# The sorted gating logits of a mixture of experts, in PSUM instead of SBUF

## Chip, cores and metric

The kernel runs on all 8 cores of one Trainium2 chip, each core on its own 4 of the 32 clips, with no traffic between the cores. The metric is the device time of the slowest core, in microseconds. Every time here is from one profiled execution or from the timed runs in the table below.

## What is computed

The reference is a small audio tower of three stages over x of 32 clips x 750 samples x 64 channels. First, a depthwise convolution of stride 2 (375 tokens per clip), a normalization over the clip and a PReLU. Second, a two-direction state-space block on the layer-normed tokens, added to them. Third, and this is where the change lies, a mixture of 8 experts on the layer-normed result, added to it:

```python
logits = xf @ gate_w + gate_b
probs = softmax(logits)
top2_vals, top2_idx = top_k(probs, 2)
cw = zeros((N, E)).at[arange(N)[:, None], top2_idx].add(top2_vals)
# for every expert: acc += cw[:, e, None] * (gelu(xf @ W1[e] + b1[e]) @ W2[e] + b2[e])
```

So per token the two largest of 8 probabilities are kept as weights and the other six become zero. All experts are computed for all tokens.

## The kernel before

**The main loop.** A core treats its 4 clips in 2 directions as 8 units (`UNITS`), each in 4 groups of 32 channels (`DG`), which gives 32 steps (`STEPS`). A step is a state scan over 375 tokens for 32 channels x 16 states, laid out as 128 partitions x 4 x 375. In each step:

- TensorE spreads delta*u of 32 channels over the partitions into `ps_du` (`replicate_du`, L742 to L749, through the helper `mm` at L550, so that every matmul of the kernel carries L550). It uses two buffers by turns, so the matmul for step s waits until the products of step s-2 are all taken (L748).
- VectorE multiplies it with B in two halves into the PSUM tile `ps_b` (L1128, "the drive"), then scans it in two halves into `states` (L1144). It waits for the decays (L1133) and, at a unit's first step, for the copies of B and C (`bcrep`, L1119).
- ScalarE makes the decays (L919) four steps ahead, and runs the other activations.
- GpSimd multiplies the states of the step with C (L1218), 128x1500 in and out of SBUF, as soon as both scans are done. It also has a few 128x750 operations for coming units (L1192 to L1210) and the sums over experts (L1187).
- TensorE adds up the weighted states of a unit ("sum", L751 to L761), and VectorE gates them (`gate`, L1153).
- SyncE issues all transfers in a fixed order, among them `bcrep` (L518) and `drep` (L506), the latter being the input of the decays.

**The order beside the loop is written out by hand.** Tables `BEFORE`, `BESIDE` and `AFTER` (L86 to L203) say for each engine which jobs of the first, second and third stage come at which step. The jobs of TensorE ("hid", "exp", "logit", "sum" and so on) write three PSUM banks `ps_job` in rotation. "warm" jobs are matmuls on a constant tile (`filler`) that nobody reads. VectorE has four places in each step: after the first half of the drive (0), after the second half (1), after the first half of the scan (2) and after the second (3).

**Gating.** Per clip it is 13 VectorE operations on 125 partitions x 24 elements (3 tokens x 8 experts) or less: `gating_op`, L1066 to L1102. Operation 0 adds the bias (L1075). Operations 1 to 3 (`max`, L1080) sort the 8 logits of each token downwards into the tile `ordered`. Operation 4 (L1083) subtracts the largest, `ordered[:, :, 0:1]`, from the logits; ScalarE takes the exponent of it (L897). Operation 5 (L1086) overwrites places 2 to 7 of `ordered` with a constant. Operations 6 to 8 (L1089, each two instructions, MATCH_VALUE_LOAD and MATCH_REPLACE8) mark the two largest. Operation 9 (L1093) forms the weights from `others` and `probs`; 10 to 12 (L1095, L1098, L1101) divide by the sum, which is kept in `of_token`, the last three columns of `ps_b`. All of them count on one semaphore, and most wait for the one before.

`GATING_AT` (L206), with two operations in each place, puts the gating of clip 0 in places 45 to 52, of clip 1 in 78 to 87, of clip 2 in 109 to 116. For clip 1, operation 4 is the first thing after the first half of step 20's drive, and operation 9 comes after the first half of step 21's scan. Clip 3 is gated after the loop (`AFTER`).

**Where tiles lie.** `logits`, `probs`, `below_first`, `others` and `ordered` are SBUF tiles of 125x3x8. `ps_b` has 128 x 1536 columns in three banks, of which the drive uses columns 0 to 1499. For the last clip TensorE writes expert outputs to `ps_b`, 384 columns from the start of each bank (L735), those of the third bank only after its gating is done (L732).

Of the kernel before, what the change touches and what calls it, by code (L numbers as in the profile page):

```python
# [28 lines left out]
T = TOKENS  # L29
# [6 lines left out]
DG, NG = DIN // ND, NSTATE // NN  # L36
# [3 lines left out]
EXPERTS, HID = 8, 128  # L40
CHUNKS, CT = 3, 125
# [271 lines left out]
def build(nc, d, out, bc_dram, dl_dram):  # L313
    with ExitStack() as ctx:
        def sb(name, shape):
            return ctx.enter_context(nc.sbuf_tensor(name, shape, F32))

        def ps(name, shape):
            return ctx.enter_context(nc.psum_tensor(name, shape, F32))

        def sem(name):
            return ctx.enter_context(nc.semaphore(name))
# [32 lines left out]
        hidden = sb("hidden", [P, EXPERTS, T])  # L355

        w["b_rep"] = hidden[:].rearrange("p e t -> p (e t)")[:, 0:NG * P].rearrange("p (g m) -> p g m", g=NG)
        logits, probs, below_first, others, ordered = (
            sb(n, [CT, CHUNKS, EXPERTS]) for n in ("logits", "probs", "below_first", "others", "ordered"))
        weight = sb("weight", [CT, CLIPS, CHUNKS, EXPERTS])  # L360
        weight_t = sb("weight_t", [CHUNKS * EXPERTS, CT])
        prod = x_or_prod[0:CT].rearrange("p (e c n) -> p e c n", e=EXPERTS, c=CHUNKS)
# [4 lines left out]
        ps_b = ps("ps_b", [P, 3 * 512])  # L367
        ps_job = ps("ps_job", [P, BANKS, 512])

        of_token = ps_b[0:CT, 3 * 512 - CHUNKS:3 * 512]  # L370

        loaded = {n: sem("in_" + n) for n in SHAPES}
        x_in = [sem(f"x_in{q}") for q in range(PAIRS)]
# [881 lines left out]
```

## Time and profile before

| quantity | value |
|---|---|
| time, median of 3 runs | 271.19 us (271.06 to 283.11) |
| time of the profiled execution | 271.27 us |
| span of its slowest core (core 1) | 269.5 us |
| spans of the 8 cores | 262.9 to 269.5 us |
| busy share on core 1: PE / DVE / ACT / POOL | 87% / 77% / 59% / 54% |
| mean granted TensorE clock by core | 0.843 to 0.900 |

The span is the time from the first to the last instruction of a core. The device time of the profiled execution is 1.77 us more than the longest span. PE is TensorE, DVE VectorE, ACT ScalarE, POOL GpSimd, SP SyncE, and PEclk is the clock that TensorE was granted, as a share of 2.4 GHz. Busy PE includes the warm matmuls.

### The profile page before, as it was taken

What the parts mean: (1) busy time and instruction counts of PE and PEld (TensorE: products, weight loads), DVE (VectorE), ACT (ScalarE), POOL (GpSimd) and SP (SyncE); (2) the same over time, 40 slices, a digit from 0 to 9 for tenths busy, and PEclk for the clock granted to TensorE, in tenths of its full rate; (3) what the DMA queues carried; (4) which work ended last, traced back from release to release, by engine and by line L of the source; (5) the groups of instructions that cost most, each with busy time, mean ns of one, the idle gap of its engine ahead of it and who ended that gap; (6) DMA issues with size and microseconds to landing.
All of it is one profiled execution on the core that took longest, in us unless ns stands there. A gap on an engine that the chain in (4) does not pass through costs nothing.

```text
span 269.5 us, 3085 instructions; the slowest of 8 cores (262.9 to 269.5 us)
## 1 busy us (share of the span) xinstructions
PE 234.1 (87%) x930; PEld 129.0 (48%) x930; DVE 208.3 (77%) x284; ACT 159.0 (59%) x286; POOL 145.4 (54%) x66
## 2 busy tenths in 40 slices
PE   4499787767899958999999769999989999979993
PEld 0224233313344433586544424688334488526793
DVE  0672888999899979999868899999799999111304
ACT  2137599889977998449527972695365530036500
POOL 0400004489996788948938975654985557500000
PEclk9569999999999985999559677995797995597955
DMA  6700055904494910598092029911910000000000
GB/s 120 230 0 0 0 129 119 230 0 136 100 208 86 213 29 0 143 197 175 6 187 56 0 72 207 212 25 17 211 30 4 0 2 0 0 14 0 2 0 14
DMA packets 15870, 21.39 MB, mean 79 GB/s; under 512 B 2018, under 2 KB 14734, under 8 KB 15854
## 3 DMA queue, kind: packets, MB, share of 16 engines
q1 hardware_dynamic: 15710, 21.17, 36.5%
q8 instruction: 8, 0.13, 0.2%
q14 instruction: 8, 0.07, 0.1%
q10 hardware_dynamic: 144, 0.03, 0.1%
HBM read 19.27 MB, written 1.92 MB: 79 GB/s over the span
## 4 chain that ended last, share of the span: by engine, by line
PE 54%; DVE 19%; issue 12%; ACT 7%; POOL 4%; DMA 2%; DVEq 0%; POOLq 0%; ACTq 0%
PE ps_job L550 39%; PE ps_du L550 11%; DVE states L1144 6%; DVE ps_b L1128 5%; PE ps_b L550 3%; ACT dec L865 3%; DMA x_or_prod<-in_x 2%; DVE h L949 2%; POOL states L1218 1%; DVE below_first L1083 1%; ACT L780 1%; POOL du L1210 1%; POOL series L1192 1%; DVE eun L1015 1%; POOL delta L1196 1%
## 5 line engine op out<-in xcount | busy, mean ns | idle before, releaser
L1218 POOL TENSOR_TENSOR states<-states,bcrep 128x1500 f32<-128x1500 f32 (+1 forms) x32 | 106.1, 3323 | 60.1 <-DVE states L1144 32.7
L1144 DVE TENSOR_TENSOR_SCAN states<-dec,ps_b 128x750 f32<-128x750 f32 x64 | 107.1, 1701 | 1.6 <-PE ps_job L550 1.3
L1128 DVE TENSOR_TENSOR ps_b<-ps_du,bcrep 128x750 f32<-128x750 f32 x64 | 57.6, 935 | 1.8 <-PE ps_du L550 1.4
L919 ACT ACTIVATE dec<-drep,decay 128x374 f32<-128x374 f32 x96 | 49.0, 594 | 9.1 <-DVE states L1144 7.5
L550 PE MATMUL ps_job<-eun,w_w 128*128 128x375 f32 x64 | 30.6, 615 | 2.6 <-DVE eun L1015 1.8
L550 PE MATMUL ps_du<-filler 128*32 128x384 f32 x48 | 25.2, 634 | 7.9 <-DVE ps_b L1128 6.6
L786 ACT ACTIVATE hidden<-ps_job,w_cols 128x375 f32<-128x375 f32 x32 | 17.9, 573 | 23.2 <-PE ps_job L550 22.4
L550 PE MATMUL ps_du<-du,w_sel_d 128*128 128x375 f32 x64 | 29.7, 557 | 1.0 <-POOL du L1210 0.6
L780 ACT ACT_TABLE_LOAD x22 | 28.2, 1283 | 3.0 <-DMA drep<-delta_scratch 1.9
L550 PEld LDWEIGHTS ps_job<-w_w,hidden 128*125 128x125 f32 x144 | 26.4, 266 | 2.0 <-issue 1.0
L550 PE MATMUL ps_job<-w_w,hidden 128*125 128x64 f32 x144 | 26.4, 343 | 0.0
L550 PE MATMUL ps_job<-states,w_sum_n 128*32 128x375 f32 x256 | 24.4, 527 | 1.2 <-POOL states L1218 1.2
L550 PEld LDWEIGHTS ps_job<-eun,w_w 128*128 128x128 f32 x64 | 14.2, 241 | 16.9 <-issue 11.3
L550 PEld LDWEIGHTS ps_du<-du,w_sel_d 128*128 128x128 f32 x64 | 12.4, 216 | 13.4 <-issue 9.4
L865 ACT ACTIVATE dec<-ps_job,decay 128x374 f32<-128x374 f32 x32 | 15.4, 568 | 3.3 <-PE ps_job L550 3.3
L550 PEld LDWEIGHTS ps_job<-states,w_sum_n 128*32 128x32 f32 x256 | 8.1, 120 | 17.5 <-issue 15.7
L885 ACT ACTIVATE sq<-ps_job 128x375 f32<-128x375 f32 x4 | 1.9, 482 | 21.6 <-PE ps_job L550 21.6
L550 PEld LDWEIGHTS ps_du<-filler 128*32 128x32 f32 x48 | 4.4, 124 | 18.7 <-DVE ps_b L1128 9.8
L1187 POOL TENSOR_TENSOR x_or_prod<-x_or_prod 125x768 f32<-125x768 f32 (+2 forms) x9 | 10.6, 1180 | 4.8 <-DVE x_or_prod L1030 4.3
L1153 DVE TENSOR_TENSOR sz<-ps_job,sz 128x375 f32<-128x375 f32 x8 | 4.3, 540 | 10.3 <-PE ps_job L550 10.3
L550 PE MATMUL ps_job<-un,w_conv_rep 128*128 128x375 f32 x32 | 11.2, 488 | 0.3 <-DVE un L982 0.3
L1192 POOL TENSOR_TENSOR series<-exp_part,series 128x750 f32<-128x750 f32 x3 | 5.4, 1808 | 10.4 <-ACT series L844 10.4
(126 smaller groups left out, 294.8 us busy)
## 6 DMA issues: line engine op xcount, KB each, us to landing
bcrep<-bc_scratch SPq DMA_DIRECT2D x28, 375.0 KB, 8.2
drep<-delta_scratch SPq DMA_DIRECT2D x24, 187.5 KB, 8.6
delta_scratch<-delta SPq DMA_DIRECT2D x3, 375.0 KB, 2.4
x_or_prod<-in_x SPq DMA_DIRECT2D x2, 375.0 KB, 6.2
bcrep<-bc_scratch SPq DMA_DIRECT2D x4, 187.5 KB, 4.1
w_w<-in_w SPq DMA_DIRECT2D x1, 512.0 KB, 9.1
out<-result SPq DMA_DIRECT2D x4, 93.8 KB
bc_scratch<-bc SPq DMA_DIRECT2D x3, 93.8 KB, 1.8
```

What stands on the lines that cost most here:

```text
L550: return pe.matmul(*args, skip_group_check=True, **kw)
L780: act.preload_act_table_set(name)
L786: act.activation(to, bank(job)[0:rows, 0:columns], func, **kw).then_inc(taken(job), 1)
L865: ins = act.activation(dec[:, n % DEC_SLOTS, k * T + 1:k * T + T], bank(entry)[:, seg(r)], ACT.Exp, scale=decay[:, 1, at:at + 1])
L919: ins = act.activation(dec[:, step % DEC_SLOTS, k * T + 1:k * T + T], drep[:, n % 2, g, seg(r)], ACT.Exp, scale=decay[:, 1, at:at + 1])
L949: v.scalar_tensor_tensor(h[:, n], x[:, n, parity, at:at + T], col("tok_w", tap), h[:, n], ALU.mult, ALU.add).then_inc(tap_added[n], 1)
L1128: v.tensor_tensor(ps_b[:, part].rearrange("p (a b) -> p a b", b=T), ps_du[:, step % 2, 0:T].unsqueeze(1).to_broadcast([P, NG // 2, T]), bc ...
L1144: v.tensor_tensor_scan(states[:, step % ST_SLOTS].rearrange(flat)[:, part][:, order], dec[:, step % DEC_SLOTS, r + i * half:r + i * half + ...
L1153: v.tensor_tensor(sz[:, n], bank(("sum", n))[:, 0:T], sz[:, n], ALU.mult).then_inc(taken(("sum", n)), 1)
L1187: g.tensor_tensor(prod[:, 0:half], prod[:, 0:half], prod[:, half:2 * half], ALU.add).then_inc(gathered, 1)
L1192: g.tensor_tensor(series[:, at], exp_part[:, at], series[:, at], ALU.subtract).then_inc(series_ready, 1)
L1218: g.tensor_tensor(states[:, step % ST_SLOTS, part], states[:, step % ST_SLOTS, part], bcrep[:, n % 2, 1, part], ALU.mult)\
```

## The change

The tile `ordered` is no longer an SBUF tile of its own. It is a view of 24 columns of `ps_b`, 1501 to 1524, on 125 partitions. They lie in the third bank, after the 1500 columns of the drive and before `of_token` (1533 to 1535). No operation, order, wait or other tile is changed; the operations that write or read `ordered` (L1080, L1083, L1086 and L1089) do so in PSUM.

```diff
-        logits, probs, below_first, others, ordered = (
-            sb(n, [CT, CHUNKS, EXPERTS]) for n in ("logits", "probs", "below_first", "others", "ordered"))
+        logits, probs, below_first, others = (
+            sb(n, [CT, CHUNKS, EXPERTS]) for n in ("logits", "probs", "below_first", "others"))
...
         of_token = ps_b[0:CT, 3 * 512 - CHUNKS:3 * 512]
+        ordered = ps_b[0:CT, NG * T + 1:NG * T + 1 + CHUNKS * EXPERTS].rearrange("p (a b) -> p a b", a=CHUNKS)
```

## Rows read from the trace of the kernel before

**Rows 1.** Spans and clocks of the cores: span, then mean granted clock.
```profile
core 1: 269.5 us, clock 0.843
...
core 3: 263.5 us, clock 0.878
...
core 6: 267.1 us, clock 0.874
```

**Rows 2.** Chain of waits that ended last: start us, us, what.
```profile
156.84 2.88 DVE below_first L1083
159.79 0.94 DVE ps_b L1128
160.76 2.49 PE ps_du L550 x4
...
178.46 15.04 PE ps_job L550 x78
```

**Rows 3.** Line 1083: duration ns min/median/max, on cores 1, 2 and 6.
```profile
L1083 DVE TENSOR_TENSOR below_first<-logits,ordered x4: 156/182/2975, 104.6 to 248.6; 125x24 f32<-125x24 f32 x4
...
L1083 DVE TENSOR_TENSOR below_first<-logits,ordered x4: 156/170/2940, 103.3 to 246.0; 125x24 f32<-125x24 f32 x4
...
L1083 DVE TENSOR_TENSOR below_first<-logits,ordered x4: 157/172/3145, 104.1 to 246.2; 125x24 f32<-125x24 f32 x4
```

**Rows 4.** Timeline of VectorE, core 1: start us, us, line, operation, [idle before <-releaser].
```profile
110.27 0.85 DVE L1093 SCALAR_TENSOR_TENSOR weight<-others,probs 125x24 f32<-125x24 f32 x1
...
112.19 0.18 DVE L1101 TENSOR_TENSOR weight<-weight,ps_b 125x24 f32<-125x24 f32 x1
...
155.90 0.95 DVE L1128 TENSOR_TENSOR ps_b<-ps_du,bcrep 128x750 f32<-128x750 f32 x1
156.75 2.98 DVE L1083 TENSOR_TENSOR below_first<-logits,ordered 125x24 f32<-125x24 f32 x1
159.79 0.92 DVE L1128 TENSOR_TENSOR ps_b<-ps_du,bcrep 128x750 f32<-128x750 f32 x1
...
169.98 0.55 DVE L1153 TENSOR_TENSOR sz<-ps_job,sz 128x375 f32<-128x375 f32 x1 [0.36 <-PE ps_job L550]
...
181.96 1.79 DVE L1128 TENSOR_TENSOR ps_b<-ps_du,bcrep 128x750 f32<-128x750 f32 x2
...
211.37 0.16 DVE L1093 SCALAR_TENSOR_TENSOR weight<-others,probs 125x24 f32<-125x24 f32 x1
```

**Rows 5.** Timeline of GpSimd, core 1.
```profile
107.72 6.73 POOL L1218 TENSOR_TENSOR states<-states,bcrep 128x1500 f32<-128x1500 f32 x2
...
156.34 3.35 POOL L1218 TENSOR_TENSOR states<-states,bcrep 128x1500 f32<-128x1500 f32 x1
164.49 3.38 POOL L1218 TENSOR_TENSOR states<-states,bcrep 128x1500 f32<-128x1500 f32 x1 [4.80 <-DVE states L1144]
...
211.59 3.39 POOL L1218 TENSOR_TENSOR states<-states,bcrep 128x1500 f32<-128x1500 f32 x1 [2.26 <-DVE states L1144]
```

**Rows 6.** Timeline of TensorE, core 1.
```profile
146.49 0.83 PE L550 MATMUL ps_du<-filler 128*32 128x384 f32 x2
...
160.76 2.49 PE L550 MATMUL ps_du<-filler 128*32 128x384 f32 x4 [2.69 <-DVE ps_b L1128]
```

**Rows 7.** Timeline of ScalarE, core 1.
```profile
159.76 0.22 ACT L897 ACTIVATE probs<-below_first 125x24 f32<-125x24 f32 x1 [1.38 <-DVE below_first L1083]
...
164.81 1.84 ACT L786 ACTIVATE hidden<-ps_job,w_cols 128x375 f32<-128x375 f32 x3 [2.94 <-PE ps_job L550]
```

**Rows 8.** Windows, core 1: us, busy of PE, PEld, DVE, ACT, POOL, then PEclk, DMA share, GB/s.
```profile
161.00:164.00 3.00, 3.00 (x6) 0.88 (x5) 3.00 (x4) 0.86 (x2) 0.00 (x0) 0.51 0.97 194
176.00:179.00 3.00, 2.56 (x14) 2.26 (x14) 3.00 (x4) 3.00 (x8) 3.00 (x1) 1.00 0.06 21
```

**Rows 9.** Gating operations, core 1: count, duration ns min/median/max.
```profile
L1080 DVE MAX8 ordered<-logits x12: 143/150/171, 101.1 to 248.4; 125x8 f32<-125x8 f32 x12
L1089 DVE MATCH_VALUE_LOAD others<-ordered,logits x12: 68/80/92, 105.8 to 249.3; 125x8 f32 x12
...
L1095 DVE TENSOR_REDUCE ps_b<-probs x4: 173/176/179, 111.0 to 249.6; 125x3 f32<-125x24 f32 x4
...
L1101 DVE TENSOR_TENSOR weight<-weight,ps_b x4: 178/178/180, 112.2 to 250.0; 125x24 f32<-125x24 f32 x4
```

**Rows 10.** TensorE's restart after the same wait, core 3, then core 6.
```profile
157.94 2.57 PE L550 MATMUL ps_du<-filler 128*32 128x384 f32 x4 [2.71 <-DVE ps_b L1128]
...
158.10 2.03 PE L550 MATMUL ps_du<-filler 128*32 128x384 f32 x4 [4.20 <-DVE ps_b L1128]
```

## Prediction

> **What bounds the kernel now.** I read four views in this order. The spans of the cores come first: core 1 is slowest with 269.5 us, and its clock of 0.843 is the lowest, so part of what separates the cores is TensorE's clock [rows 1]. Second is the chain of waits that ended last. Most of it is TensorE and VectorE by turns, and one link is out of proportion: 2.88 us of a subtraction on 24 elements per partition, `below_first` at L1083 [rows 2]. Third, that line by itself: four executions on a core, the shortest 156 ns, the longest 2975 ns on core 1, 2940 on core 2 and 3145 on core 6 [rows 3]. I looked at all eight cores; each has one such execution, always clip 1's, and the longest are between 2940 and 3146 ns. So it is no accident of one core. Fourth, the timelines of VectorE and GpSimd side by side. The subtraction starts at 156.75 and ends at 159.73; GpSimd's product L1218, on SBUF tiles only, runs from 156.34 to 159.69 [rows 4, 5]. They end together within 0.04 us. The two engines share no semaphore at this place, so VectorE stands still until GpSimd's instruction is over.
>
> Which operands make it stand still can be read too. L1093 takes two SBUF inputs (`others`, `probs`) and at 110.27 needed 0.85 us, to 111.12. GpSimd then ran two products in 6.73 us from 107.72, so their border is near 107.72 + 6.73/2 = 111.09: VectorE got in at the border. L1101 takes one SBUF and one PSUM input, writes SBUF, and at 112.19, in the middle of the second product, needed 0.18 us [rows 4, 5]. The drive L1128 (one PSUM, one SBUF input) runs at 0.92 to 0.95 us throughout. So what waits in this kernel is a VectorE operation with both tensor inputs in SBUF while GpSimd works on SBUF. The change takes one of L1083's two inputs out of SBUF.
>
> **What the change removes.** L1083 now has the operand kinds of L1101. Clip 1's execution goes from 2.98 us to about 0.16: minus 2975 - 156 = 2819 ns, say -2.82 us [rows 3].
>
> Is it on the path? Behind it in VectorE's queue stands the second half of step 20's drive (159.79), and TensorE stood 2.69 us for exactly that, since its next matmuls need the `ps_du` buffer [rows 4, 6]. VectorE is busy without a gap up to that point and behind it until 169.62, so both of the engines that make the chain move up by the whole amount, to 157.94 for TensorE's restart. What is late next could be any of three, and I checked each:
>
> - ScalarE waited only 1.38 us for `below_first` [rows 7], so it moves up by 1.38 only. But its hidden activations then waited 2.94 us for TensorE, more than the 2.82 - 1.38 = 1.44 us by which it lags. Hidden, at no cost; without that cover it would be up to 1.44 us.
> - GpSimd ended the product at 159.69 in any case, and this doesn't move. Its next one starts at 164.49 after 4.80 us of idling for the scan [rows 5]; moved up to 161.67 there is still 1.98 us of air.
> - The transfers of `bcrep` for step 24 are issued when GpSimd's product is over, so they don't move either. The DMA engines are nearly full in 161 to 164 (0.97) and nearly idle in 176 to 179 (0.06), while step 24's drive starts at 181.96, then at 179.1 [rows 4, 8]. At least 3 us are left.
>
> Later the bound is TensorE itself: 15.04 us in one piece from 178.46 [rows 2]. It works through a fixed queue, and the earlier start is handed on by it whole. After the loop the chain is TensorE again, and it starts from the same restart. So I count all of the 2.82 us.
>
> **A second, smaller gain.** After standing, TensorE was granted 0.51, that is 1.2 GHz, in 161 to 164 [rows 8]: four filler records took 2.49 us there, while two at full clock took 0.83, so four would be 1.66 [rows 6]. 0.83 us could come back, if the clock doesn't fall. VectorE has little use of it: in step 21 it waits 0.36 us for TensorE (169.98) [rows 4] and is the bound otherwise. So the gain is between 0 and 0.36; I take 0.3, as there is no long pause ahead of the fillers any more.
>
> **What the change adds.** Per clip seven instructions touch PSUM where latency may count: three MAX8 write it, L1083 and three MATCH_VALUE_LOAD read it (the memset isn't waited for by its reader at a critical place, and MATCH_REPLACE8 itself reads `logits`). The trace has no MAX8 into PSUM. The nearest rows: L1101 with one PSUM input has 178 ns against 156 for L1083 undisturbed, so 22 ns for a read; L1095 from SBUF to PSUM 176 against the same 156, so 20 ns for a write [rows 3, 9]. From below nothing (the engine overlaps the start of an instruction with the end of the one before, so latency can vanish); a saving I exclude since both neighbours are slower, not faster. From above I allow twice the 22, or 0.3 us per clip. With 0.022 it is 7 x 0.022 = 0.15 us per clip. Clips 0 and 1 are gated where VectorE is the bound, so 0.3 us; clip 2 where TensorE is the bound, and clip 3 beside TensorE's last jobs, both at nothing, up to 0.3 us more if that cover is gone. I take +0.3, between 0 and 1.2 (four clips at 0.3). Nothing else is queued on `ps_b`'s third bank: the drive and the scan that use it are VectorE's own, in order, and TensorE writes there only after clip 3's gating.
>
> One rule speaks against the change. The Trainium skill ("VectorE: DVE Perf Modes", section on the TRN2 errata) gives a PSUM-sourced VectorE operation a fixed 120 cycles where an SBUF-sourced one has 58, so 62 cycles or about 65 ns more. By that estimate the four reads per clip would cost 0.26 us, and two clips 0.5 us. The row for a PSUM input next to one without shows 22 ns, about a third of it, and my sum goes by the row.
>
> **The sum.** 269.5 - 2.82 - 0.3 + 0.3 = 266.7 us of span, and with the 1.77 us around it (271.27 - 269.5) 268.4 us; its reference, the profiled execution, is 0.08 us above the median of the runs. That is 1.0% faster. What a measurement of this kernel can tell from no change is about 2%, so I forecast a difference within it. A check by another way: from TensorE's restart to the end it is 108.7 us on core 1, 105.6 on core 3 and 109.0 on core 6 [rows 1, 6, 10]. Core 1 restarts latest; with 157.94 and the longest rest, 109.0, it ends at 266.9, so 268.7 us.
>
> **Rivals.**
>
> *The clock takes it back.* The work of the last 108 us is the same on every core, and its length differs by 3.4 us (105.6 to 109.0); mean clocks differ with it [rows 1, 10]. Everything now starts 2.8 us earlier, and where TensorE's low clock falls changes. One more slow stretch as in 161 to 164, 3.4 us long at half rate in the part bound by TensorE, costs 1.7 us: 270.1 us. For: such differences are there. Against: the slowest core has already one of the longest rests, so the luck is mostly spent.
>
> *The clock gives more.* The slow stretch behind the pause goes and one less falls into the TensorE-bound part: 268.4 - 1.7 = 266.7 us. For: the pause is gone. Against: it must happen on the slowest of all eight cores.
>
> *The stall moves to L1093* (the other side). L1093 keeps both inputs in SBUF. In clip 2 it starts at 211.37 for 0.16 us, and GpSimd starts its product only at 211.59, 0.22 us later [rows 4, 5]. If, through the new positions, L1093 came 0.22 us later against GpSimd, it would wait 3.39 - 0.16 = 3.2 us: 268.4 + 3.2 = 271.6 us, slower than before. Against: GpSimd is released by the same scan that L1093 follows directly, so they move together; and clip 1's L1093 (behind the first half of step 21's scan) keeps its phase with the product of 164.49 in the same way. The Trainium skill ("SBUF — State Buffer", section "Who interferes with whom") has it that the second of such a pair to issue is blocked until the first is done; by that rule, too, all hangs on those 0.22 us.
>
> *The change doesn't do what it says.* If it is the output side in SBUF, or the place, that waits and not the second input, L1083 stays at 2.98 us, and with PSUM latency the time is 271.3 + 0.3 = 271.6 us. Against: L1101, also writing SBUF, didn't wait in the middle of a product.
>
> **How the numbers follow.** Forecast, 267.4 to 269.4: 0.63. Clock takes it back, around 270.1: 0.15. Clock gives more, around 266.7: 0.13. Stall moves: 0.05. No effect: 0.04. The range 266.0 to 270.8 leaves out the last two cases and the far ends of the clock cases; it also holds PSUM latency at its upper bound (268.4 + 0.9 = 269.3). Faster by over 2% needs less than 265.8, which only two lucky clock stretches would give: 0.04. Slower by over 2% needs more than 276.6, for which I have no mechanism: 0.01. Within 2%: 0.95.
>
> **What would show it.** In the changed profile: all four L1083 at 0.16 to 0.25 us on all cores, and gone from the chain; no wait of 2.7 us of TensorE for `ps_b` at step 20, restart near 158; ScalarE's 1.38 us wait gone; L1093 of clip 1 still near 0.35 and of clip 2 at 0.16; MAX8 near 170 ns and MATCH_VALUE_LOAD near 100. The prediction is wrong if L1083 keeps a long execution, if another VectorE line takes about 3 us in its stead, or if VectorE is 2.8 us ahead at 165 us and the end isn't.

## The result, and the profile after

| | before | changed |
|---|---|---|
| time, median of 15 runs | 271.2 us | 268.95 us |
| ratio | | 0.988, 95% interval 0.984 to 0.992 |
| profiled execution: time, longest span | 271.27, 269.5 (core 1) | 267.82, 266.0 (core 2) |
| spans of the 8 cores | 262.9 to 269.5 | 261.1 to 266.0 |

The forecast was 268.4 us, 266.0 to 270.8. A later comparison gave 0.980 (0.969 to 0.991) for the same kernel. In some executions of either kernel the cores of one die run at a lower granted clock and take some per cent longer; the ratios leave those out (the medians don't), and in the three profiled executions of that kind (the second one of the kernel before, e2 and e8) the stages compared below agree between the two dies within 0.5 us. Line numbers after the edit are one higher.

The line that was out of proportion, in the changed kernel (count, duration ns min/median/max; cores 2, 1 and 6, to set against [rows 3]):

```profile
L1084 DVE TENSOR_TENSOR below_first<-logits,ps_b x4: 152/164/178, 103.9 to 245.0; 125x24 f32<-125x24 f32 x4
...
L1084 DVE TENSOR_TENSOR below_first<-logits,ps_b x4: 155/162/178, 103.9 to 241.2; 125x24 f32<-125x24 f32 x4
...
L1084 DVE TENSOR_TENSOR below_first<-logits,ps_b x4: 155/161/178, 104.1 to 242.9; 125x24 f32<-125x24 f32 x4
```

No execution is over 0.18 us on any core, where each core had one of 2.94 to 3.15. The kernel before also had a second, smaller wait of the same kind that the prediction didn't count: clip 0's subtraction took 0.27 to 0.30 us on three cores in one profiled execution and up to 0.70 in the other; changed, it takes 0.15 or 0.16 everywhere. The timeline of the changed kernel around clip 1's subtraction, core 2, all engines (start us, us, engine, line, operation, idle before and its releaser):

```profile
155.10 0.79 PE L551 MATMUL ps_du<-du,w_sel_d 128*128 128x375 f32 x2
155.15 0.93 DVE L1129 TENSOR_TENSOR ps_b<-ps_du,bcrep 128x750 f32<-128x750 f32 x1
...
155.75 3.35 POOL L1219 TENSOR_TENSOR states<-states,bcrep 128x1500 f32<-128x1500 f32 x1
...
155.99 0.17 DVE L1084 TENSOR_TENSOR below_first<-logits,ps_b 125x24 f32<-125x24 f32 x1
156.22 0.93 DVE L1129 TENSOR_TENSOR ps_b<-ps_du,bcrep 128x750 f32<-128x750 f32 x1
...
157.20 1.48 PE L551 MATMUL ps_du<-filler 128*32 128x384 f32 x4 [1.31 <-DVE ps_b L1129]
...
157.80 0.22 ACT L898 ACTIVATE probs<-below_first 125x24 f32<-125x24 f32 x1
...
160.93 3.41 POOL L1219 TENSOR_TENSOR states<-states,bcrep 128x1500 f32<-128x1500 f32 x1 [1.83 <-DVE states L1145]
...
164.00 0.38 DVE L1094 SCALAR_TENSOR_TENSOR weight<-others,probs 125x24 f32<-125x24 f32 x1
...
166.01 0.52 DVE L1154 TENSOR_TENSOR sz<-ps_job,sz 128x375 f32<-128x375 f32 x1
...
166.66 0.18 DVE L1102 TENSOR_TENSOR weight<-weight,ps_b 125x24 f32<-125x24 f32 x1
```

Against [rows 4 to 7]: GpSimd's product again begins shortly before the subtraction (0.24 us; 0.41 on core 1 of the kernel before), and now the subtraction doesn't wait for it. TensorE still waits 1.31 us for the second half of the drive, where it waited 2.69. Its four filler records take 1.48 us, not 2.49. ScalarE no longer waits for `below_first`. VectorE no longer waits 0.36 us at clip 1's gate (166.01; the gate is its multiplication that takes a unit's sum from TensorE). L1094 keeps its 0.38 us.

In the chain that ended last (start us, us, what) the 2.88 us link of [rows 2] is gone, and the long piece of TensorE is still there, 0.48 us longer (changed, core 2, against core 1 before):

```profile
156.08 0.08 DVE below_first L1084
...
174.46 15.52 PE ps_job L551 x78
```

**Where the time went.** VectorE's instructions cut both kernels into the same stages. Each number below is the mean over the 8 cores of the difference between two starts in VectorE's timeline; each kernel has two profiled executions.

| stage | before | changed | difference of the means |
|---|---|---|---|
| start to clip 1's `eun` (L1015) | 147.52, 146.87 | 147.48, 147.22 | +0.15 |
| to clip 1's weights (L1101) | 21.02, 21.03 | 17.41, 17.36 | -3.64 |
| to clip 2's `eun` | 28.87, 28.85 | 30.05, 29.48 | +0.91 |
| to the end | 68.90, 68.90 | 68.13, 68.96 | -0.36 |
| span | 266.31, 265.65 | 263.07, 263.02 | -2.94 |

The stage with the stall is shorter by 3.64 us, more than the stall, and the next one gives 0.91 us of it back. Part of that is regained later: from clip 1's weights to the end the kernel before takes 97.77 and 97.75 us, the changed one 98.18 and 98.44, so 0.55 us of it is still missing at the end. The forecast was for the slowest core, whose span fell by 3.5 us in the first pair of profiled executions (269.5 to 266.0) and by 1.5 in the second (268.6 to 267.1); the means over the cores are steadier, so the argument goes by them.

### The profile page after: what moved, and what is told of

It is laid out like the page before. It is cut to its first block, busy times and chain, and to the rows that moved or that the text cites. A ratio compares the mean times of both kernels' runs of the same rounds, so it can differ in the third digit from the quotient of the medians.

```text
span 266.0 us, 3085 instructions; the slowest of 8 cores (261.1 to 266.0 us)
## 1 busy us (share of the span) xinstructions
PE 232.0 (87%) x930; PEld 128.1 (48%) x930; DVE 205.1 (77%) x284; ACT 158.8 (60%) x286; POOL 145.4 (55%) x66
## 4 chain that ended last, share of the span: by engine, by line
PE 52%; DVE 20%; issue 13%; ACT 7%; POOL 4%; DMA 2%; DVEq 0%; POOLq 0%; ACTq 0%
PE ps_job L551 37%; PE ps_du L551 11%; DVE states L1145 10%; DVE ps_b L1129 6%; PE ps_b L551 3%; ACT dec L866 3%; DMA x_or_prod<-in_x 2%; POOL states L1219 1%; DVE h L950 1%; ACT L781 1%; POOL du L1211 1%; POOL series L1193 1%; POOL delta L1197 1%; POOL delta L1203 1%; DVE weight L1094 0%
## 5 line engine op out<-in xcount | busy, mean ns | idle before, releaser
L551 PE MATMUL ps_job<-eun,w_w 128*128 128x375 f32 x64 | 29.3, 590 | 2.3 <-DVE eun L1016 1.8
L551 PE MATMUL ps_du<-filler 128*32 128x384 f32 x48 | 24.4, 613 | 6.5 <-DVE ps_b L1129 5.2
L551 PE MATMUL ps_du<-du,w_sel_d 128*128 128x375 f32 x64 | 28.8, 542 | 1.5 <-DVE ps_b L1129 0.8
L781 ACT ACT_TABLE_LOAD x22 | 28.2, 1283 | 1.4 <-PEq L1245 0.7
L551 PEld LDWEIGHTS ps_job<-w_w,hidden 128*125 128x125 f32 x144 | 27.2, 275 | 2.0 <-issue 1.0
L551 PE MATMUL ps_job<-w_w,hidden 128*125 128x64 f32 x144 | 27.2, 354 | 0.0
L551 PEld LDWEIGHTS ps_job<-eun,w_w 128*128 128x128 f32 x64 | 13.3, 228 | 15.9 <-issue 10.0
```

The source lines that it names most:

```text
L551: return pe.matmul(*args, skip_group_check=True, **kw)
L781: act.preload_act_table_set(name)
```

## Experiments

Ratios are to the kernel before on the same chip, with 95% intervals.

| kernel | clip 1's subtraction, us | `eun` to weights | weights to next `eun` | ratio |
|---|---|---|---|---|
| before (two executions) | 2.92 to 3.15 | 21.02, 21.03 | 28.87, 28.85 | 1 |
| changed (two) | 0.17 | 17.41, 17.36 | 30.05, 29.48 | 0.980 (0.969 to 0.991) |
| e1 `logits` in PSUM | 0.17 | 17.40 | 29.48 | 0.986 (0.979 to 0.993) |
| e2 stall put back | 0.17, and 2.96 to 3.16 for the extra | 20.96 | 28.82 | none formed |
| e3 only output in PSUM | 2.95 to 3.15 | 20.93 | 28.35 | none formed |
| e4 product halved | 1.37 to 1.57 | 18.85 | 28.83 | none formed |
| e5 gating later | 0.16 to 0.69 | 19.22 | 29.76 | 0.986 (0.979 to 0.994) |
| e6 `others` too | 0.17 | 17.19 | 29.92 | 0.983 (0.975 to 0.991) |
| e7 GpSimd only writes | 0.17 | 17.42 | 30.22 | none formed |
| e8 two fillers less | 2.93 to 3.15 | 20.32 | 30.31 | none formed |
| e9 two fillers more | 0.17 | 17.13 | 30.76 | 0.992 (0.988 to 0.995) |

The stages are means over the cores, in us, from one profiled execution each except where two are given. Two rival readings of the stall stood at the start: that a VectorE instruction with both tensor inputs in SBUF can't run beside GpSimd's SBUF instructions, or that the tile `ordered`, its place or the output side was at fault.

**e1: the other input in PSUM.**

```diff
+        logits = ps_b[0:CT, NG * T + 1:NG * T + 1 + CHUNKS * EXPERTS].rearrange("p (a b) -> p a b", a=CHUNKS)
```
with `ordered` in SBUF as before.

> Here ordered stays in SBUF and logits, the other input of the subtraction, goes to the same spare PSUM columns. If what waits is a VectorE operation with both inputs in SBUF, clip 1's subtraction takes 0.15 to 0.25 us on all cores, TensorE's wait for step 20's drive falls from 2.7 us to about 1.3 us, and the time is that of the change, ratio 0.985 to 0.993. If it was the tile ordered itself (its address, or being freshly written in SBUF by MAX8), the subtraction keeps about 2.98 us and the ratio is 1.00. The operand latency by itself should show in MAX8, which reads PSUM here.

The subtraction takes 0.17 us on all cores and the stage 17.40 us, as in the changed kernel. TensorE's wait for the drive is 1.26 to 1.33 us on three cores and 2.28 on two, and on the other three none shows. MAX8, which now reads PSUM, has a median of 156 ns (core 1) for 150 on core 1 before. The tile doesn't matter; that one of the two inputs is out of SBUF does.

**e3: only the output in PSUM.**

```diff
-                    ins = v.tensor_tensor(below_first[:], logits[:], wide(ordered[:, :, 0:1]), ALU.subtract)
+                    v.tensor_tensor(below_raw, logits[:], wide(ordered[:, :, 0:1]), ALU.subtract).then_inc(subtracted, 1)
+                    v.wait_ge(subtracted, c + 1)
+                    ins = v.tensor_copy(below_first[:], below_raw)
```

> Both inputs of the subtraction stay in SBUF; only its output goes to the spare PSUM columns, and a second operation copies it to below_first. If the inputs decide, clip 1's subtraction still takes about 2.98 us and the copy behind it 0.17 us. If it is the output side in SBUF that waits, the subtraction takes 0.18 us, and the copy (PSUM to SBUF) may take over the wait of about 2.8 us.

GpSimd's timeline, then VectorE's, core 1:

```profile
158.88 3.35 POOL L1222 TENSOR_TENSOR states<-states,bcrep 128x1500 f32<-128x1500 f32 x1
```
```profile
159.30 2.97 DVE L1085 TENSOR_TENSOR ps_b<-logits,ordered 125x24 f32<-125x24 f32 x1
162.31 0.18 DVE L1087 COPY below_first<-ps_b 125x24 f32<-125x24 f32 x1
```

The subtraction ends at 162.27 and the product at 162.23. The subtraction writes no SBUF at all and still waits, and the copy behind it takes no wait over, so it is the input side.

**e4: the product halved.** In step 19 GpSimd multiplies only the first half of the states.

```diff
-                part = slice(0, NG if step < STEPS - 1 else NG // 2)
+                part = slice(0, NG if step < STEPS - 1 and step != 19 else NG // 2)
```

> The kernel before, with GpSimd's product of step 19 on the first half of the states only (the other half is left unmultiplied): 750 elements in place of 1500, about 1.65 us in place of 3.35. If the stall lasts as long as GpSimd's instruction, it starts about 0.41 us after it and ends with it: the subtraction takes 1.2 to 1.4 us in place of 2.98, and TensorE's wait is about 1.0 us. If the stall has another cause of its own length, it stays at 2.98.

GpSimd, then VectorE, core 1:

```profile
155.68 1.77 POOL L1218 TENSOR_TENSOR states<-states,bcrep 128x750 f32<-128x750 f32 x1
```
```profile
156.04 1.44 DVE L1083 TENSOR_TENSOR below_first<-logits,ordered 125x24 f32<-125x24 f32 x1
```

The one ends at 157.48, the other at 157.45, so the stall lasts as long as what is left of GpSimd's instruction. A stall 1.54 us shorter on core 1 (2.98 - 1.44) made the stage 2.01 us shorter there (20.72 to 18.71). Most of the rest is VectorE's wait of 0.36 us at clip 1's gate, gone on seven of the cores; on core 6, where the fillers ran at low clock (2.77 us for 1.48 elsewhere), it is 1.17 us.

**e7: GpSimd only writes.** The product of step 19 becomes a memset of the same columns.

```diff
+                if step == 19:
+                    g.memset(states[:, step % ST_SLOTS, part], 0.0).then_inc(weighted, 1)
+                    return
```

> The kernel before with GpSimd's product of step 19 replaced by a memset of the same 1500 columns, which only writes SBUF (the states of this step are zeroed and not multiplied). If the stall needs a GpSimd instruction that reads SBUF, the subtraction takes 0.16 us although it starts while the memset runs. If any GpSimd instruction on SBUF blocks it, it ends with the memset.

GpSimd, then VectorE, core 0:

```profile
153.28 1.35 POOL L1219 MEMSET states<- 128x1500 f32 x1
```
```profile
153.74 0.17 DVE L1083 TENSOR_TENSOR below_first<-logits,ordered 125x24 f32<-125x24 f32 x1
```

The subtraction, both inputs in SBUF, starts and ends within the memset: no wait. The Trainium skill ("SBUF — State Buffer", section "Who interferes with whom") says that a VectorE instruction with two SBUF inputs contends with a GpSimd instruction that reads SBUF and not with one that only writes it; with e1, e3 and this run the traces agree in each part. A memset differs from the product in length too (1.35 us for 3.35), but it covers the subtraction on all eight cores, ending 0.70 to 0.93 us after it. No run has a GpSimd instruction that reads SBUF and doesn't write it.

**e2: the stall put back into the changed kernel.**

```diff
+                    if c == 1:
+                        v.tensor_tensor(extra[:], logits[:], w["gate_b"][:], ALU.subtract)
                     ins = v.tensor_tensor(below_first[:], logits[:], wide(ordered[:, :, 0:1]), ALU.subtract)
```

> The changed kernel with one more VectorE operation of 125x24, logits minus gate_b, both in SBUF, into a tile that nobody reads, directly ahead of clip 1's subtraction. If the gain is the removal of the stall and all of it is on the path, this operation takes about 2.9 us, TensorE waits again about 2.7 us for step 20's drive, and the ratio is back at 0.998 to 1.003. If part of the gain came from elsewhere (other latencies, the layout of SBUF), the time stays below that of before although the stall is there: ratio 0.990 to 0.995.

VectorE, core 1:

```profile
155.88 3.02 DVE L1086 TENSOR_TENSOR extra<-logits,w_gate_b 125x24 f32<-125x24 f32 x1
158.82 0.17 DVE L1087 TENSOR_TENSOR below_first<-logits,ps_b 125x24 f32<-125x24 f32 x1
```

An instruction that nobody needs takes over the wait; the real subtraction behind it takes 0.17 us. Both stages are back where they were before the change: 20.96 and 28.82 against 21.0 and 28.9. TensorE waits 2.70 us again on that core. So the whole of what the change did to these two stages, the part given back too, comes from the stall and not from the tile's new place. For the time as a whole the run is too weak: four timed runs lie between 268.62 and 273.48 us (median 271.82 against 272.51), so the second branch, a small gain from elsewhere, isn't excluded. Clip 0's smaller wait would be one such: it is absent here (0.15 or 0.16 us).

**e5: all in SBUF, the gating two places later.**

```diff
-GATING_AT = {0: (45, 51), 1: (78, 86), 2: (109, 115)}
+GATING_AT = {0: (45, 51), 1: (80, 86), 2: (109, 115)}
```

> All tiles in SBUF as before; only the places of clip 1's first nine gating operations are two later (80 in place of 78), so that the subtraction comes after the first half of step 20's scan, when GpSimd's product of step 19 has ended. If it is the overlap in time with GpSimd that costs, clip 1's subtraction takes 0.16 us and from its old place to the weights of clip 1 the kernel is as fast as the changed one: ratio 0.984 to 0.993. If PSUM itself were what helps, it stays at 1.00. A risk: the exponents come some 3 us later, and if that holds up the weights, the gain is smaller, 0.993 to 0.998.

VectorE, then GpSimd, core 6:

```profile
158.43 0.16 DVE L1083 TENSOR_TENSOR below_first<-logits,ordered 125x24 f32<-125x24 f32 x1
...
163.97 1.70 DVE L1093 SCALAR_TENSOR_TENSOR weight<-others,probs 125x24 f32<-125x24 f32 x1
165.59 0.17 DVE L1095 TENSOR_REDUCE ps_b<-probs 125x3 f32<-125x24 f32 x1
```
```profile
155.10 3.35 POOL L1218 TENSOR_TENSOR states<-states,bcrep 128x1500 f32<-128x1500 f32 x1
160.49 3.38 POOL L1218 TENSOR_TENSOR states<-states,bcrep 128x1500 f32<-128x1500 f32 x1 [2.04 <-DVE states L1144]
163.82 1.80 POOL L1210 TENSOR_TENSOR du<-delta,xs 128x750 f32<-128x750 f32 x1
```

The subtraction is out of the way (0.16 us on six cores, 0.67 and 0.69 on two), but L1093 now comes 0.15 us after the start of GpSimd's next instruction and waits for that one, 1.70 us. In the kernel before (core 1) it came 0.27 us ahead of that instruction and took 0.35 us, up to the end of the product in front of it. This is the mechanism of the third rival, that the stall moves to L1093, made real by another edit, in clip 1 and not 2, and with another GpSimd instruction. The stage is 19.22 us, 1.83 longer than with the change. The expectation of a stage as short as the changed kernel's fell. Its ratio does not show that; the mean over the cores of the spans does, 265.1 us over 6 runs against 262.8 over 4 for the changed kernel and 266.8 over 4 for the one before, all on the same chip.

**e8: the stall, without the fillers behind it.** The jobs warm 1011 and 1001 of step 20 are left out of the kernel before.

> The kernel before, with the stall, but without the two filler jobs (warm 1011 and 1001) that TensorE runs first after it. The subtraction stays at 2.98 us. If VectorE's wait of 0.36 us for TensorE at clip 1's gate (1.6 us on two cores) comes from TensorE working through the slow clock behind the stall, it is gone here, and from eun to weights it takes 20.4 us or less in place of 20.7 (cores with the short wait). If the wait belongs to something else, it stays.

The subtraction keeps its 2.93 to 3.15 us. VectorE's wait at clip 1's gate (0.36 us on six cores, 1.65 and 1.57 on cores 0 and 4 before) is gone on seven cores, 0.27 on the eighth, and the stage falls from 21.02 to 20.32 us. So this wait is TensorE being late with its queue, the fillers in it. The run doesn't tell their length from the clock, as it takes the fillers away whole. That the clock counts is seen in the kernel before: cores 0 and 4 have 7 us of low clock behind the stall and wait 1.6 us, the others 3 to 4 us of it and wait 0.36. It is the second part of what the change gains: 21.02 - 20.32 = 0.70, and with the subtraction's 2.88 us (3.05 to 0.17, mean of the cores) it is 3.58 of the measured 3.64. But the next stage takes 30.31 us, 1.4 more, a giving back as in the changed kernel. It splits by core: on cores 0, 1, 4 and 6 the clock didn't fall in the 11 us behind the stall, then was low for 23 us, and the stage took 32.0 to 32.1 us; on the others it was low for 6 to 7 us directly behind the stall, and the stage took 28.1 to 29.0.

**e9: fillers against the giving back.** e6 with

```diff
-        24: [('du', 25), ('exp', 1, 2), ('exp', 1, 3), ('base', 1), ('sum', 5)],
+        24: [('warm', 1031), ('warm', 1032), ('du', 25), ('exp', 1, 2), ('exp', 1, 3), ('base', 1), ('sum', 5)],
```

> e6_others_too with two more filler jobs ahead of the matmul of step 25, where TensorE's clock falls early in the changed kernel. They cost about 0.8 us of TensorE. If the low clock among the expert outputs is what gives 1 us back, and fillers hold it off, the stage from clip 1's weights to clip 2's eun falls from 29.9 to 28 to 29 us and the ratio is 0.977 to 0.983. If they don't hold it off, the stage is 0.8 us longer, near 30.7, and the ratio 0.984 to 0.990.

The stage is 30.76 us, 0.84 longer than in e6, the number of the second branch. Its mechanism isn't what happened, though. The four filler records take 1.48 us of TensorE, not 0.8, and the clock is low for less of the stage, 11.8 us in the mean of the cores against 14.4 in e6 (read in units of one microsecond): they do hold part of it off, and cost more than that gives back. The ratio of 0.992 is a little above the range that I had put beside it.

**e6: `others` over `ordered`.** With `others = ordered` in PSUM, L1093 has one SBUF input too.

> The changed kernel with others as a view of the same PSUM columns as ordered: MATCH_REPLACE8 writes its 8 results over the 8 values that MATCH_VALUE_LOAD has taken in. L1094 then has one SBUF input. If two SBUF inputs are the whole rule, clip 0's execution falls from 0.84 to about 0.17 us and clip 1's from 0.38 to about 0.17, so 0.9 us in all, of which 0.7 to 0.9 us reach the end: 0.3% faster than the changed kernel, which the ratios (0.981 to 0.990 against before) can hardly tell, but VectorE's timeline can. If L1094 waits for another reason, both stay as they are.

VectorE, then GpSimd, core 0:

```profile
109.32 0.16 DVE L1095 SCALAR_TENSOR_TENSOR weight<-ps_b,probs 125x24 f32<-125x24 f32 x1
```
```profile
106.76 6.73 POOL L1220 TENSOR_TENSOR states<-states,bcrep 128x1500 f32<-128x1500 f32 x2
```

In the middle of a product it takes 0.16 us, where it took 0.85. Clip 1's takes 0.16 in place of 0.38. From clip 0's logits to its weights it is 10.57 us against 11.31 and 11.49 in the kernel before. The mean span over the cores is 262.7 us (6 runs) against 262.8 for the changed kernel (4 runs), with a scatter of 0.9 us between executions: a gain of that size is not told apart from nothing. The stages show it, the time doesn't.

**a and b again.** The two kernels themselves, once more.

> The changed kernel once more, for a comparison on the same chip with the next three. Ratio 0.984 to 0.993, as before.

> The kernel before, profiled once more, to see how its stages scatter from one execution to the next. In the traces so far, from clip 1's eun (L1015) to its weights (L1101) it took 21.0 us in the mean of the cores against 17.4 for the changed kernel, and from there to clip 2's eun 28.9 against 30.0. If the second difference (about 1 us given back through TensorE's clock) is the change's doing, it stands again: 28.2 to 29.2 here. If it is chance, it lies anywhere between 28 and 31.

Before, the two executions agree within 0.02 us in the stages of 21.0 and 28.9 us. The changed kernel's two differ by 0.57 us in the second of them (30.05 and 29.48), and both lie above 28.9. The giving back is the change's doing.

## TensorE's clock, where 0.9 us went back

Windows of the kernel before, core 2 (us, busy of PE, PEld, DVE, ACT, POOL, then PEclk, DMA share, GB/s), from its clip 1 weights at 168.5:

```profile
168.00:180.00 12.00, 11.57 (x60) 9.85 (x58) 11.96 (x15) 11.12 (x21) 6.78 (x3) 1.00 0.45 87
180.00:189.00 9.00, 9.00 (x40) 5.57 (x43) 9.00 (x9) 3.74 (x8) 5.52 (x3) 0.65 0.48 101
```

The changed kernel, core 0, from its clip 1 weights at 166.3:

```profile
166.00:173.00 7.00, 5.86 (x30) 5.07 (x30) 6.97 (x9) 6.46 (x12) 4.69 (x2) 1.00 1.09 223
173.00:189.00 16.00, 15.76 (x64) 11.57 (x68) 14.98 (x15) 8.75 (x18) 9.97 (x6) 0.51 0.38 82
```

The same jobs follow in both. Before, core 2 has 12 us at the full 2.4 GHz and then a part of 9 us at 1.2; changed, core 0 has 7 us at full clock and then nearly 16 at 1.2. These are near the ends of what the cores show. In units of one microsecond from the weights on, the low stretch is 6 to 11 us long on every core in both executions of the kernel before, and the stage takes 28.2 to 29.2 us. In the changed kernel it is about 17 us on four cores of the first execution (stage 31.04), 14 on three (29.4), and 10 to 11 in two pieces on one (28.07). Directly behind the subtraction it is the other way round: the kernel before has 3 to 7 us at low clock there, the changed kernel none from the start of its fillers on. The time at low clock moved from a place where VectorE is the bound to one where TensorE is. Where the time is lost can be seen in VectorE's wait at its next gate, 22 to 25 us behind the weights, before (core 1), then changed (cores 2 and 0):

```profile
193.57 0.55 DVE L1153 TENSOR_TENSOR sz<-ps_job,sz 128x375 f32<-128x375 f32 x1 [1.24 <-PE ps_job L550]
```
```profile
190.06 0.55 DVE L1154 TENSOR_TENSOR sz<-ps_job,sz 128x375 f32<-128x375 f32 x1 [1.72 <-PE ps_job L551]
```
```profile
191.37 0.55 DVE L1154 TENSOR_TENSOR sz<-ps_job,sz 128x375 f32<-128x375 f32 x1 [3.39 <-PE ps_job L551]
```

The stages of these cores are 28.90, 29.38 and 31.04 us, and each less this wait is 27.7 us. So it is on all eight cores in all four executions of the two kernels (27.65 to 27.74): whatever the stage loses, VectorE loses in this one wait for TensorE, 1.2 us in the mean of the cores before and 2.4 and 1.8 changed. The trade goes on behind it. Cores with a stage of 31.04 take 66.4 us from there to the end, with the clock low for about 24 us; those with 28.07 or 29.4 take 69.5 to 70.1, with 32 to 35 us of it. Before, 66.4 to 67.5 and 69.9 to 70.1 occur in the same way.

## Why the prediction was right, point by point

1. *The stall is GpSimd's instruction, through the second SBUF input.* Shown from four sides: input and not output (e3), either input will do (e1), as long as GpSimd's instruction (e4), only if that reads SBUF (e7).
2. *-2.82 us, all of it on the path.* The subtraction went from 2.98 to 0.17 us. In the mean of the cores it is 2.88 (3.05 to 0.17). Putting the wait back brought both stages back (e2).
3. *ScalarE, GpSimd and the transfers hide their lag.* They did: no new wait of VectorE or TensorE for any of them lies between subtraction and weights in the timeline above, and VectorE has no wait for a transfer up to clip 2's `eun`. GpSimd had 1.83 us of air for the 1.98 foreseen.
4. *-0.3 us at clip 1's gate, between 0 and 0.36.* Right on the slowest core (0.36), whose fillers went from 2.49 to 1.48 us. On cores 0 and 4 it was 1.6, so 0.67 in the mean, 0.70 by e8: mis-sized, since I had read this wait on one core.
5. *+0.3 us of PSUM latency.* Mis-sized; it measured nothing. MAX8 has a median of 159 ns for 150, MATCH_VALUE_LOAD 86 for 80, the subtraction's shortest is 152 for 156. Clip 0's gating took 11.26 and 11.31 us from logits to weights against 11.31 and 11.49, but this holds the small waits of its subtraction and of L1093; without those two instructions it is 10.26 us against 10.25. That is the lower bound, nothing, that I named and didn't take. The 0.3 us came from rows of other instructions, L1101 and L1095, whose excess of 22 and 20 ns didn't carry over to these. Here are the rows of the changed kernel that answer to [rows 9]:

```profile
L1081 DVE MAX8 ps_b<-logits x12: 154/159/179, 100.4 to 244.8; 125x8 f32<-125x8 f32 x12
...
L1090 DVE MATCH_VALUE_LOAD others<-ps_b,logits x12: 70/86/97, 105.1 to 245.7; 125x8 f32 x12
```

   The Trainium skill's 62 cycles (65 ns) for a PSUM source ("VectorE: DVE Perf Modes", section on the TRN2 errata) would have been far too much: the two forms whose input moved differ by -4 and +6 ns.
6. *TensorE hands the earlier start on whole.* This step failed. It hands on what its clock lets it: 0.91 us of 3.64 came back in the next stage, and 0.55 was still missing at the end. I had it as the first rival, at 1.7 us and 0.15, and took it for luck of single cores; it is systematic in the mean, and on single cores it comes in steps (28.1, 29.4, 31.05).
7. *L1093 stays as it is.* 0.33 to 0.37 us in clip 1 before, 0.38 or 0.39 after, and 0.16 in clip 2 in both; e5 shows how near the other outcome is.

The sum of the terms as measured in the mean, -3.64 + 0.91 and -0.21 for the two outer stages, is -2.94 us against the -2.8 forecast. That it comes so close is in part luck: 4 and 5 missed towards too small a gain, 6 towards too large a one. What stays open: the timed runs on one chip differ by 4.0 us in the mean of the cores (266.8 over 4 runs, 262.8 over 4), 1.1 more than the two pairs of profiled executions. Single executions of one kernel scatter by 0.9 us in that mean, and nothing here attributes the difference. Nor did any run show why the clock falls earlier when it hasn't fallen before.

## What to carry to other kernels

A small VectorE instruction whose longest execution is many times its shortest is worth setting beside GpSimd's timeline. If they end together and both of its tensor inputs lie in SBUF, try one of them in PSUM: here either one freed it, and moving the output alone didn't. Moving it in time worked here only until it met the next GpSimd instruction. And when a wait goes, check TensorE's granted clock in the stage behind: part of the gain can come back there.

## What I had not expected of the hardware

- A GpSimd memset over SBUF doesn't hold up a VectorE instruction with two SBUF inputs (0.17 us, wholly within 1.35 us of memset), while a product does for all of its remaining length (2.98 and 1.44 us).
- After TensorE's waits of 2.3 us or less (changed kernel) the four filler records take 1.48 us, at full clock; after the 2.7 us and more of the kernel before, 2.0 to 2.8. The second gain goes with it.
- PSUM as source or target of these tiny instructions moves their rows by -4 to +9 ns, and clip 0's gating by 0.01 us.
